# Attention scores one step ahead, and loads and weight copies reordered, in a layer on eight cores

**Profile.** The page is one execution under the profiler, slowest core; times in us unless marked ns, Lnnn a source line. Parts: engine busy times, 40 slices in busy tenths (PEclk is TensorE's granted clock), DMA queues, the critical chain, the costliest instruction groups (busy, mean ns, idle before and its releaser), DMA issues.

```text
span 1980.1 us, 30653 instructions; the slowest of 8 cores (1958.3 to 1980.1 us)
## 1 busy us (share of the span) xinstructions
PE 1441.3 (73%) x9577; PEld 810.9 (41%) x9693; DVE 493.1 (25%) x1119; ACT 628.9 (32%) x880; POOL 161.3 (8%) x246
## 2 busy tenths in 40 slices
PE   0388867877777774037979996899999999888460
PEld 0144322444444442013434444776676676333120
DVE  0576486211111111023531022221111111011122
ACT  0455664577777770012320001311111111213120
POOL 2000000000000000000003000000000000032333
PEclk9999898999999997568989997899999999888785
DMA  9728999999869999998379888999745445799996
GB/s 170 192 100 146 109 113 116 111 115 114 208 101 150 112 107 135 133 131 162 142 152 250 216 258 238 182 178 171 202 168 184 182 171 191 262 321 317 294 302 203
DMA packets 93599, 351.82 MB, mean 178 GB/s; under 512 B 10640, under 2 KB 38288, under 8 KB 71312
## 3 DMA queue, kind: packets, MB, share of 16 engines
q0 software_dynamic: 28928, 162.07, 54.7%
q1 hardware_dynamic: 49264, 153.10, 23.6%
q10 hardware_dynamic: 15264, 34.68, 4.9%
HBM read 405.39 MB, written 142.11 MB: 276 GB/s over the span
## 4 chain that ended last, share of the span: by engine, by line
PE 46%; DMA 20%; ACT 10%; DVE 7%; issue 7%; another core or an unknown queue 6%; POOL 2%; SPq 1%; ACTq 0%; DVEq 0%; POOLq 0%
PE PS L1162 20%; ACT A_T L578 9%; PE PS L1102 6%; DMA eo<-eo_st 4%; PE PS L1009 4%; PE PS L1045 4%; DMA base_d<-xr 3%; PE PS L1020 3%; PE PS L962 2%; PE PS L913 2%; DMA router_sb<-router 2%; DMA g<-eo,pos 2%; PE PS L1130 2%; POOL g L400 2%
## 5 line engine op out<-in xcount | busy, mean ns | idle before, releaser
L1162 PE MATMUL PS<-ring,hTs 128*128 x2944 | 381.2, 272 | 30.4 <-issue 13.0
L1162 PEld LDWEIGHTS PS<-ring,hTs 128*128 128x128 bf16 x2944 | 283.9, 97 | 114.4 <-issue 48.0
L578 ACT ACTIVATE A_T<-PS,ebias 128x1024 bf16<-128x1024 f32 x256 | 272.0, 1111 | 92.6 <-PE PS L1020 92.2
L1162 PE MATMUL PS<-ring,a_sp 128*128 x629 | 167.6, 408 | 59.7 <-DMA ring<-w_bf 33.9
L1009 PE MATMUL PS<-V,A_T 128*128 128x129 bf16 x2048 | 160.2, 221 | 56.4 <-ACT A_T L578 56.0
L1009 PEld LDWEIGHTS PS<-V,A_T 128*128 128x128 bf16 x2048 | 123.1, 97 | 147.7 <-issue 139.8
L628 ACT ACTIVATE sg<-PS 128x128 f32<-128x128 f32 x184 | 51.1, 278 | 373.4 <-PE PS L1162 373.4
L1045 PE MATMUL PS<-WoT,aoT 128*128 128x512 bf16 x496 | 118.3, 393 | 39.2 <-DMA bo_row<-bo 26.9
L877 DVE TENSOR_TENSOR at<-sg,PS 128x128 bf16<-128x128 f32 x184 | 52.9, 287 | 373.7 <-ACT sg L628 373.7
L1020 PE MATMUL PS<-q,K 128*128 128x512 bf16 x464 | 137.6, 381 | 4.1 <-ACT V L545 1.0
L1162 PEld LDWEIGHTS PS<-ring,a_sp 128*128 128x128 bf16 x644 | 66.0, 103 | 149.6 <-issue 85.4
(11 more groups left out here) (177 smaller groups left out, 1346.0 us busy)
## 6 DMA issues: line engine op xcount, KB each, us to landing
ring<-w_bf SPq DMA_DIRECT2D x64, 1024.0 KB, 7.7
w_bf<-wgu POOLq DMA_DIRECT2D x32, 1024.0 KB, 28.5
w_bf<-wdn POOLq DMA_DIRECT2D x32, 1024.0 KB, 30.3
ring<-wgu POOLq DMA_DIRECT2D x32, 1024.0 KB, 19.8
eo<-eo_st ACTq DMA_DIRECT2D x92, 256.0 KB
x_in<-x_full SPq DMA_DIRECT2D x16, 1024.0 KB, 6.2
hs<-zero SPq DMA_DIRECT2D x23, 512.0 KB, 6.9
hTs<-hs SPq DMA_DIRECT2D x23, 512.0 KB, 30.9
```

What stands on the lines that cost most here:

```text
L578: e.activation(self.A_T[:, half], self.PS[:, half], AF.Exp, bias=self.ebias[:, 0:1], scale=SCL).then_inc(self.exp_out, 1)
L1162: ins = e.matmul(out, stat, self.ring_bytes[:, bass.ds(at + first, 2 * width)].bitcast(BF16), **flags)
```

**Old kernel.**

| quantity | value |
|---|---|
| time, median of 3 runs | 1983.09 us (1980.41 to 2036.93) |
| time of the profiled execution | 1981.7 us |
| its span, slowest core | 1980.1 us (cores 1958.3 to 1980.1) |
| busy: PE, ACT, DVE, POOL | 1441.3, 628.9, 493.1, 161.3 us |
| chain of waits: PE, DMA, ACT, DVE | 46%, 20%, 10%, 7% |
| attention, 380 to 743 us: PE, ACT busy; DMA share; granted clock | 269.5, 270.4 us; 0.93; 1.00 |
| 743 to 788 us: PE busy; DMA share; granted clock | 18.5 of 45 us; 1.01; 0.70 |
| 788 to 934 us: the same | 54.4 of 146 us; 0.97; 0.69 |
| experts' first products, 1254 to 1671 us: PE busy; DMA share | 398.1 of 417 us; 0.67 |
| copies to bf16 (L331) | 64, from 172.2 to 906.5 us; one about every 9.5 us while nothing else holds them |
| first load of a chunk from the bf16 copy (L466) | issued at 1404.0 us |
| rmsw_row load, issue to landing | 127.2 us |

**Reference program.**

```python
# x: (4, 2048, 2048); LAT = 512, NH = 16, HD = 128
q_lat  = layernorm(x) @ Wq_down.T + bq_down
kv_lat = layernorm(x) @ Wkv_down.T + bkv_down
q_half = q_lat @ Wq_up.T + bq_up;   q = concat([q_half, rotary(q_half)])
k_half = kv_lat @ Wk_up.T + bk_up;  k = concat([k_half, rotary(k_half)])
v = kv_lat @ Wv_up.T + bv_up
attn = softmax(q @ k.T / sqrt(128))            # 16 heads
x = x + (attn @ v) @ Wo.T + bo
h = rmsnorm(layernorm(x)) * rms_weight
topv, topi = top_k(softmax(h @ router_w), 2)   # 8 experts, weights topv / sum(topv)
moe = sum over the two experts of w * (silu(h @ w_gate) * (h @ w_up)) @ w_down
sh  = (silu(h @ sw_gate) * (h @ sw_up)) @ sw_down
x = x + moe + sh
```

**Change tried.** TensorE issues scores of step g+1 ahead of the product of step g-1, and A_T has three buffers. PRE, the number of expert chunks loaded as fp32, becomes 52, so that 44 are copied to bf16, all ahead of the shared expert's chunks. The norm weights and the first x tile are loaded after 16 of the 32 blocks of attention, the output bias when V is done. The bias of V is added when V leaves PSUM, by VectorE for the chunks from the 16th on (by a matmul for the first 16). The five small bias and position loads move to ScalarE's queue, the router load goes behind the weights with a semaphore of its own, and the waits at the start are split up. The shared expert's chunks come in another slot order, and some SBUF addresses change to make room.

```diff
-PRE = 32
+PRE = 52
+SG = (4, 7, 3, 5, 1, 0, 2, 6)
+SD = (3, 1, 0, 2)
...
-        self.A_T = sb("A_T", 2048, BF16, TAIL)
+        self.A_T = sb("A_T", 3 * 1024, BF16, TAIL)
...
     def gpsimd_program(self, e):
+        weight("w2", self.W2, "wkvdT", LAT)
...
-        for t, n in ((self.bqd, "bqd"), (self.bkvd, "bkvd"), (self.bqup, "bqup"), (self.bkup, "bkup"),
-                     (self.pos0_sb, "pos0")):
-            e.dma_start(out=t[:, :], in_=d[n][:, :]).then_inc(self.small_in, 16)
-        weight("w1", self.W1, "wqdT", LAT)
-        e.dma_start(out=self.router_sb[:, :].rearrange("p (k e) -> p k e", e=NE),
-                    in_=d["router"].rearrange("(k p) e -> p k e", p=P)).then_inc(self.small_in, 16)
...
         weight("w5", self.W5, "wvupT", H)
+        e.dma_start(out=self.router_sb[:, :].rearrange("p (k e) -> p k e", e=NE),
+                    in_=d["router"].rearrange("(k p) e -> p k e", p=P)).then_inc(self.w_in["router"], 16)
...
         e.wait_ge(self.xln_ready, 14)
-        for i in range(20):
+        for i in range(18):
             to_bf16(i)
-        e.wait_ge(self.norm_done, 48)
-        e.dma_start(out=self.bv_bc[:, :], in_=d["bv"][0:1, :].to_broadcast([P, H])).then_inc(self.w_in["bias"], 16)
-        for i in range(20, 34):
+        e.wait_ge(self.va_out, 16)
+        e.wait_ge(self.vd_out, 48)
+        e.dma_start(out=self.bo_row[0:1, :], in_=d["bo"][:, :]).then_inc(self.w_in["bo"], 16)
+        for i in range(18, 30):
             to_bf16(i)
         e.wait_ge(self.pv_done, 8 * 16)
         e.dma_start(out=self.WoT[:, :].rearrange("p (k m) -> p k m", m=H),
                     in_=d["woT"].rearrange("(k p) m -> p k m", p=P)).then_inc(self.w_in["wo"], 16)
+        for i in range(30, 96 - PRE):
+            to_bf16(i)
...
-        chunk(0, d["sgu"][0])
-        chunk(1, d["sgu"][1])
-        for i in range(34, 48):
-            to_bf16(i)
         e.wait_ge(self.ao_out, 32)
-        e.dma_start(out=self.bo_row[0:1, :], in_=d["bo"][:, :]).then_inc(self.w_in["bias"], 16)
-        for i in range(48, 96 - PRE):
-            to_bf16(i)
...
+        for f in range(8):
+            if f == 2:
+                e.wait_ge(self.tile_out[5], 16)
+                e.wait_ge(self.stt_done, 6)
+            if f == 3:
+                e.wait_ge(self.o_done, 32)
...
+            chunk(SG[f], d["sgu"][f])
...
     def sync_program(self, e):
+        e.wait_ge(self.pv_done, 8 * 16)
+        x_tile(0)
+        e.dma_start(out=self.rmsw_row[:, :], in_=d["rmsw"][0:1, :].to_broadcast([P, H])).then_inc(self.w_in["rmsw"], 16)
         e.wait_ge(self.pv_done, 8 * 32)
-        for tc in range(3):
-            x_tile(tc)
-        e.dma_start(out=self.rmsw_row[:, :], in_=d["rmsw"][0:1, :].to_broadcast([P, H])).then_inc(self.w_in["rmsw"], 16)
+        x_tile(1)
+        x_tile(2)
...
     def scalar_program(self, e):
-        e.wait_ge(self.const_ready, 1)
+        for t, n in ((self.bkvd, "bkvd"), (self.bqd, "bqd"), (self.bqup, "bqup"), (self.bkup, "bkup"),
+                     (self.pos0_sb, "pos0")):
+            e.dma_start(out=t[:, :], in_=self.d[n][:, :]).then_inc(self.small_in, 16)
+        e.wait_ge(self.const_ready, 2)
...
-        e.wait_ge(self.small_in, 6 * 16)
...
         for g in range(256):
+            third = slice((g % 3) * 1024, (g % 3) * 1024 + 1024)
             half = slice((g % 2) * 1024, (g % 2) * 1024 + 1024)
             e.wait_ge(self.sc_done, g + 1)
-            if g >= 2:
-                e.wait_ge(self.pv_done, g - 1)
-            e.activation(self.A_T[:, half], self.PS[:, half], AF.Exp, bias=self.ebias[:, 0:1],
+            if g >= 3:
+                e.wait_ge(self.pv_done, g - 2)
+            e.activation(self.A_T[:, third], self.PS[:, half], AF.Exp, bias=self.ebias[:, 0:1],
                          scale=SCL).then_inc(self.exp_out, 1)
...
     def vector_program(self, e):
-        e.wait_ge(self.const_ready, 1)
-        e.wait_ge(self.small_in, 6 * 16)
-        e.wait_ge(self.ifr_ready, 1)
...
-        for v in range(32, 64, 2):
+        for v in range(16, 64):
             grp, tc, out, b = self.v_chunk(v)
             e.wait_ge(self.v_done, v + 1)
-            e.tensor_copy(out, self.bank(b).rearrange("p (h x) -> p h x", x=P)).then_inc(self.vd_out, 1)
+            e.tensor_add(out, self.bank(b).rearrange("p (h x) -> p h x", x=P),
+                         self.bv_bc[:, (grp - 1) * 512:grp * 512].rearrange("p (h x) -> p h x", x=P)).then_inc(self.vd_out, 1)
...
     def tensor_program(self, e):
-        for R in range(32):
-            h, qt = divmod(R, 2)
-            for jp in range(8):
-                g = R * 8 + jp
-                if g >= 2:
-                    e.wait_ge(self.exp_out, g - 1)
-                for kc in (2 * jp, 2 * jp + 1):
-                    ins = e.matmul(self.bank(kc % 4), self.K_h[h][:, kc * P:(kc + 1) * P],
-                                   self.q_h[h][:, qt * 512:(qt + 1) * 512], start=True, stop=True)
-                ins.then_inc(self.sc_done, 1)
-                if jp >= 1:
-                    weighted(R, jp - 1, h)
-            weighted(R, 7, h)
+        scores(0)
+        for g in range(256):
+            if g + 1 < 256:
+                scores(g + 1)
+            if g >= 1:
+                weighted(g - 1)
+        weighted(255)
```

More of the change, by code:

```diff
@@ L32 @@
 CONST_BASE = 17024
-MAIN = CONST_BASE + 6496
+MAIN = CONST_BASE + 4128
 SBUF_TOP = 229344
@@ L139, in tensors @@
         self.ef = const("ef", 16, F32)
[L140 to L143, removed]
         self.cnt = const("cnt", NE, F32)
@@ L160, in tensors @@
         self.V2 = [sb(f"V{i}", 8 * 16 * 129, BF16, 49152 + i * G2) for i in range(2)]
-        self.A_T = sb("A_T", 2048, BF16, TAIL)
-        self.ao = [sb(f"ao{i}", H, BF16, TAIL + 4096 + i * 4096) for i in range(8)]
-        self.bv_bc = sb("bv_bc", H, BF16, 201216)
-        self.zero = sb("zero", 256, BF16, 205312)
+        self.A_T = sb("A_T", 3 * 1024, BF16, TAIL)
+        self.ao = [sb(f"ao{i}", H, BF16, TAIL + 6144 + i * 4096) for i in range(8)]
+        self.bv_bc = sb("bv_bc", 1536, BF16, 203264)
+        self.bv_row = sb("bv_row", 512, BF16, 202240, 1)
+        self.zero = sb("zero", 258, BF16, 207360)
         self.W1 = sb("W1", 16 * LAT, BF16, 0)
@@ L177, in tensors @@
         self.ang = sb("ang", 1024, F32, TAIL)
-        self.rsc = [sb(f"rsc{i}", 512, F32, TAIL + i * 2048 if i < 2 else 65792 + (i - 2) * 2048) for i in range(4)]
+        self.rsc = [sb(f"rsc{i}", 512, F32, TAIL + i * 2048 if i < 2 else 65664 + (i - 2) * 2048) for i in range(4)]
         self.kv_latT = [sb(f"kv_latT{m}", S, BF16, 168448 + m * 4096) for m in range(4)]
@@ L181, in tensors @@
         self.rtmp = sb("rtmp", 1024, F32, 201216)
-        self.sq = [sb(f"sqt{i}", 512, BF16, 201216 + i * 1024) for i in range(4)]
+        self.sq = [sb(f"sqt{i}", 512, BF16, 69760 + i * 1024 if i < 3 else 201216) for i in range(4)]
         R0 = 65536
@@ L188, in tensors @@
         self.ring_bytes = self.ring.bitcast(U8)
-        self.x_t = [sb(f"x_t{i}", H, F32, R0 + (2 + i) * 8192) for i in range(3)]
+        self.rmsw_row = sb("rmsw_row", H, F32, R0)
+        self.x_t = [sb(f"x_t{i}", H, F32, R0 + (1 + i) * 8192) for i in range(3)]
         self.aoT = [sb(f"aoT{i}", H, BF16, R0 + 5 * 8192 + i * 4096) for i in range(2)]
         self.h32 = sb("h32", H, F32, R0 + 6 * 8192)
-        self.rmsw_row = sb("rmsw_row", H, F32, R0 + 7 * 8192)
         self.hT = sb("hT", 16 * NTOK, BF16, R0 + 8 * 8192)
-        self.bo_row = sb("bo_row", H, BF16, 201216, 1)
-        self.pick = sb("pick", 8 * NE, F32, 205312)
+        self.bo_row = sb("bo_row", H, BF16, 203264, 1)
+        self.oh = [sb(f"oh{i}", 8 * NE, F32, 203264 + i * 256) for i in range(2)]
+        self.rank = sb("rank", 8 * NE, F32, 203776)
+        self.pick = sb("pick", 8 * NE, F32, 204032)
+        self.mask = sb("mask", 8 * NE, BF16, 204288)
+        self.prior = sb("prior", 9 * NE, BF16, 204416)
         self.xr = [sb(f"xr{i}", H, F32, R0 + (8 + i) * 8192) for i in range(4)]
@@ L220, in semaphores @@
         self.const_ready, self.small_in, self.ifr_ready = sem("const_ready"), sem("small_in"), sem("ifr_ready")
-        self.w_in = {n: sem(f"{n}_in") for n in ("w1", "w2", "w3", "w4", "w5", "bias", "wo", "rmsw")}
+        self.w_in = {n: sem(f"{n}_in") for n in ("w1", "w2", "w3", "w4", "w5", "bv", "bo", "wo", "rmsw", "router")}
         self.x_in_sem = [sem(f"x_in_sem{i}") for i in range(3)]
@@ L277, in v_evac @@
     def v_evac(self, v):
-        if v < 32:
-            return "act", v + 1
-        return ("act", 32 + (v - 32) // 2 + 1) if v % 2 else ("dve", (v - 32) // 2 + 1)
+        return ("act", v + 1) if v < 16 else ("dve", v - 15)
     def out_store(self, e, n):
@@ L291, in gpsimd_program, with weight @@
         own = Chain(e, self.pool_own)
+        def weight(w, t, n, width):
+            e.dma_start(out=t[:, :].rearrange("p (k m) -> p k m", m=width),
```

(153 more changed lines are left out.)

4 lines of the change are left out of this document (removed).

**Estimate beforehand.** The prediction took a chain of waits to bound the kernel, with ScalarE alone setting attention's pace after the change. Its terms summed as 1983 - 28 - 80 - 97 + 5 = 1783 us; it forecast 1780 us, range 1735 to 1825.

**Outcome.** Run time went down by 11.2%.

The kernel after takes 1758.9 us (median of 4 runs, 1756.85 to 1767.12) against 1982.8 us: a ratio of 0.8876 with a 95% interval of 0.8854 to 0.8898. Now and then an execution of either kernel runs some per cent longer, with a lower granted clock on the cores of one die, and the ratios here leave such executions out. The profiled execution took 1757.1 us and its slowest core spans 1755.5 us, 224.6 us less than the slowest core of before.

What follows compares the result with a forecast made beforehand.

Steps and rivals of the forecast that it cites:

- The three stretches: Parts of the chain of waits touched: the start (28 us saved), attention (about 80 us) and after attention (about 97 us).
- After attention: From attention's end: bias and norm weights loaded ahead, sixteen copies gone, projection undisturbed; about 97 us saved of 274 us.
- The 20 us that it added: Behind attention: last early copies, first expert chunks and x tiles 1 and 2 still collide; 20 us added.
- Attention: In attention: scores one step ahead and a third buffer let ScalarE alone set the pace; about 80 us saved.
- the 9 us allowed for starts and ends of blocks: In attention: 256 exps at 1.06 us make 271 us, with starts some 280 us.
- Start: At the start: statistics wait only for the first x tile; with DMA full, 28 us of 44 counted as saved.
- More fp32 loads: Expert stage: twenty more chunks loaded in fp32, DMA near full, TensorE hardly waiting; 5 us added.
- a rival's price: Expert stage, in the slower case (chance 0.02): extra fp32 loads run at the copies' 9.5 us and cost 58 us.
- V's evacuation: Evacuating V with the bias on VectorE: neutral, since TensorE limits that part.
- The way in which the kernel was not to be faster: TensorE at half clock in attention (98 us more), dear fp32 loads, saving after attention lost: about 2110 us; slower 0.02.

**Why the prediction was right, and where its terms were off.**

The prediction said 1780 us, 1735 to 1825, faster; 1758.9 us was measured. The three stretches were the right ones, and the sum came close, in part because errors of its terms offset each other: the start gave 19 us and the stretch behind attention 12 us more than counted, attention 8 us less.

**After attention: 97 us predicted, 109 us measured; this is the main cause.** It lies in the copies to bf16 that stood behind attention, not in the place of the loads. Changing only the number of chunks loaded as fp32 in the kernel before, from 32 to 48, so that no copy is issued behind attention, brought the kernel to 0.947 of its time (0.9445 to 0.9497), 105 us, and this stretch from 277.5 to 180.8 us. Putting sixteen copies back into the kernel after brought its stretch from 168.2 to 299.9 us, with all loads still early. The prediction had read the waits on the bias (25 us) and the norm weights (82 us) and said that both loads now lie ahead and the copies are gone; it made one term of that. That step was right in its sum and left open which of the two counts. The chain of before named the loads because they came last, but they were late because of the copies: without copies issued there the norm weights landed after 33.7 us instead of 127.2 us from the same place in the program. Something that the prediction did not name stood under the 82 us of the norm weights: the store of the first x tile. SyncE's issues in the kernel before:

```profile
787.65 0.33 SPq L426 DMA_DIRECT2D base_d<-x_t  x1
902.05 0.33 SPq L418 DMA_DIRECT2D x_t<-x_full  x1
```

The store was issued 1 us ahead of that wait and landed after 114.3 us, 31 us behind the norm weights, and only then was the fourth tile's load issued into its buffer. So earlier norm weights alone need not help. With sixteen copies put back into the kernel after, its norm weights early, the first three stores took 52, 70 and 71 us, one behind the other; with no copy issued behind attention, stores took 3.9 us in the median. Moving the loads behind attention in the kernel after cost 35 us of the stretch; with the copies back as well it cost nothing (298.0 against 299.9 us). The 20 us that it added for late copies, chunks and x tiles in each other's way was about 9 us too many: projection at 141 us and a tail of 16 us make 157 us, and 168 us were measured.

The Trainium skill says, in DMA: Bandwidth & Descriptors, section Queues, rings and completion order, that a DMA engine takes turns between the queues for which it has work, a packet at a time. The runs agree in direction: a 1 MB load on SyncE's queue took 38.1 us from issue to landing beside copies on GpSimd's queue, and 4.8 to 5.4 us without.

**Attention: 80 us predicted, 72 us measured.** ScalarE does set the pace, as predicted, and faster than taken: seven exps in 7.15 us are 1.02 us each, not 1.06. The step that failed was the 9 us allowed for starts and ends of blocks. ScalarE stood idle 27.9 us inside attention. A part is 0.2 us at most blocks, 32 of them, 6 us. Most of the rest goes with a few holes of 1.4 to 2.8 us in which TensorE's records show no wait (2.82 us at 374.80 us and 2.40 us at 404.11 us in the chain). Behind the first of these the granted clock was 0.53 from 377.6 to 384.0 us, mostly the lower of its two levels, 1.2 GHz: two scores took 1.06 us there instead of 0.59 us, and ScalarE waited 0.6 us before each of the next two exps. What makes the holes was not tried. Five of them are of 1.4 us or more, and each overlaps one of the 22 transfers of 16 KB that the profile counts as instructions on queue 8 in attention; the other 17 such transfers passed without one. That points to the loading of instructions and does not show it. Of the 72 us about 14 were lost again behind attention (9 in the mean of the eight cores): with the old order of TensorE in the otherwise new kernel, attention took 364.3 us but the stretch behind it 154.1 instead of 168.2 us, since the copies and x tiles had more time, and the kernel was only 58 us slower.

**Start: 28 us predicted, 47 us measured; the term most off.** The step said that the DMA engines are full there and that only 28 of 44 us would be gained. Full they were (0.95), but only to about 90 us; from there to 170 us their share in the kernel before was 0.35, so full engines at the start did not set the end of this stage. With the statistics starting at 6.8 instead of 53.7 us, the whole shift of 47 us stayed to the end of the down-projections (161.0 against 207.8 us). With the router load early in the queue again but waited for by nobody, they started at 7.5 us: it was the wait, which in the kernel before was for the router load, landed at 53.5 us, and for five small loads, landed by 30 us.

**More fp32 loads: 5 us predicted, 1.3 us measured.** The experts' gate and up stage took 475.3 us against 474.0, with its DMA share up from 0.71 to 0.87. (The prediction took the earlier twenty loads to be issued within 132 us; the trace has 144 us, from 1258 to 1402 us, and no more than a rival's price hangs on it.) There was room, so the copies left out had bought nothing there.

**V's evacuation: neutral predicted, and nothing clear was measured.** The stage from the first down-projection to the first exp took 283.4 us against 285.8 us on the slowest cores, but 282 to 289 us over the eight cores of the kernel after.

What remained is small: the shared expert took 7.6 us more on the slowest core, with holes of about 2 us each between matmuls that have no recorded wait; four other cores of the same execution took 115 to 116 us, less than the 121.1 us of before, so that the change is not shown to be the reason. No run was made for it.

The way in which the kernel was not to be faster, TensorE at half its clock in attention, came only for the short stretches behind holes: over the whole of attention the granted clock was 0.96, against 1.00 before.

**What to carry to other kernels.**

A wait names the load that came last, and not what kept it: look at what else was in the queues while it was under way, and price that with one changed constant before moving the load. Work done ahead "while the engines are free" (here 64 copies) has to end before the next stage that streams through few buffers. Here one engine waited for each store to land before it issued the next load and the next store, so the stores stood one behind another and each one's landing time counted in full. A wait for small things at the start cost its full length here, although the DMA engines were busy during it, because they stood idle later.

**What the runs showed of the hardware.**

- A converting copy from DRAM to DRAM (2 MB fp32 to 1 MB bf16) was let in about every 9.4 us with three under way (32 of them from 172.2 to 462.3 us in the kernel before), at a DMA share of 0.89 to 1.02; a 1 MB load on another queue took 38.1 us beside them, and 4.8 us without.
- The router load, 32 KB in small pieces, took 44 us to land in the kernel before, 90.0 us in the kernel after and 73.3 us with its place put back early, where the first projection started at 44.3 us against 44.1 us.
- Back to back, exps over 128x1024 from PSUM came every 1.02 us (seven in 7.15 us) though each is recorded with 1.11 us.
- After TensorE had stood for 5.1 us, sixteen matmuls that take 3.45 us otherwise took 6.57 us (at 684.78 us in the kernel after), nearly half the rate, at a granted clock of 0.55. In the stretch behind attention the mean granted clock was 0.74 of 2.4 GHz with sixteen copies put back, and 0.94 in the kernel after.
